# Two 1024-column adds of GpSimd issued as eight adds of 256 columns, in a transformer block on one core

### Which function is being tuned?

```python
# attention
q = elu(x @ Wq.T + bq) + 1;  k = elu(x @ Wk.T + bk) + 1;  v = x @ Wv.T + bv   # 16 heads of 16
KV = einsum('bhsd,bhsm->bhmd', k, v)
Z = 1 / (einsum('bhsd,bhd->bhs', q, k.sum(axis=2)) + 1e-6)
attn = einsum('bhsd,bhmd,bhs->bshm', q, KV, Z) @ Wo.T + bo
x = layernorm(x + attn)
# feed-forward
h = layer_norm(x, ln1_g, ln1_b) @ ternary(w1).T + b1      # 256 -> 1024
h = layer_norm(gelu(h), ln2_g, ln2_b) @ ternary(w2).T + b2  # 1024 -> 256
x = layernorm(x + h)
```

### What does the change do?

Both adds are issued once for each of the four tiles of 256 columns, in place of once over 1024 columns with a broadcast operand. The semaphore of the first is raised by the last of its four adds, that of the second by each of its four, so its waits are for four times the count.

```diff
             def rows_plus_bo(h):
 
                 pool.wait_ge(x_loaded[h.par], 16 * (h.n // 2 + 1) + 16 * h.lap)
-                pool.tensor_tensor(x_bo[:, h.par], x_in[:, h.par], bo_all[:, None, :].to_broadcast([P, NT, E]),
-                                   ALU.add).then_inc(x_bo_made, 1)
+                for t in range(NT):
+                    rows = pool.tensor_tensor(x_bo[:, h.par, t], x_in[:, h.par, t], bo_all[:], ALU.add)
+                rows.then_inc(x_bo_made, 1)
...
                 pool.wait_ge(x1_made, h.at(NT, NT))
-                pool.tensor_tensor(x1_e[:, h.par], x1_e[:, h.par], e_all[:, None, :].to_broadcast([P, NT, E]),
-                                   ALU.add).then_inc(x1_e_made, 1)
+                for t in range(NT):
+                    pool.tensor_tensor(x1_e[:, h.par, t], x1_e[:, h.par, t], e_all[:],
+                                       ALU.add).then_inc(x1_e_made, 1)
...
-                    pool.wait_ge(x1_e_made, h.at(1, 0))
+                    pool.wait_ge(x1_e_made, h.at(NT, 0))
...
-            pool.wait_ge(x1_e_made, a.n)
+            pool.wait_ge(x1_e_made, NT * a.n)
...
-            pool.wait_ge(x1_e_made, NH)
+            pool.wait_ge(x1_e_made, NT * NH)
...
-            dve.wait_ge(x1_e_made, NH)
+            dve.wait_ge(x1_e_made, NT * NH)
```

### What does the profiler show before the change?

One profiled execution on the slowest core, in us unless ns is written; L12 is line 12 of the kernel. 1 busy time (PEld: TensorE's weight loads), 2 busy tenths in 40 slices (PEclk: granted clock), 3 DMA queues, 4 the chain that ended last, 5 costly groups with the idle time before them and its releaser, 6 DMA issues.

```text
span 692.4 us, 12674 instructions
## 1 busy us (share of the span) xinstructions
PE 647.3 (93%) x4055; PEld 549.6 (79%) x4055; DVE 564.5 (82%) x1390; ACT 389.2 (56%) x674; POOL 358.8 (52%) x460
## 2 busy tenths in 40 slices
PE   6998899999999999999999999999999999988795
PEld 4776678787887878788788878878887878977685
DVE  6676577889898789987898798987899787978887
ACT  4544557647574764658376574847566574704461
POOL 3104106249193755829374572928366391874763
PEclk9999999999999999999999999999999999999799
DMA  8100000001000010100000010000001000000002
GB/s 285 43 2 30 1 1 1 30 3 38 23 32 30 6 55 0 61 0 30 30 30 31 0 61 0 30 30 30 30 0 62 1 1 31 1 32 1 22 9 92
DMA packets 7678, 20.72 MB, mean 30 GB/s; under 512 B 704, under 2 KB 3168, under 8 KB 7648
## 3 DMA queue, kind: packets, MB, share of 16 engines
q1 hardware_dynamic: 7636, 20.33, 8.0%
q10 hardware_dynamic: 12, 0.00, 0.0%
HBM read 11.94 MB, written 8.39 MB: 29 GB/s over the span
## 4 chain that ended last, share of the span: by engine, by line
PE 64%; DVE 20%; issue 10%; ACT 3%; POOL 1%; DMA 1%; SPq 1%; DVEq 0%; ACTq 0%; POOLq 0%
PE M L528 14%; PE T L499 11%; PE M L604 10%; DVE g_lo L1138 9%; PE F L586 8%; PE M L565 7%; PE state L541 4%; DVE st L1064 4%; PE F L516 4%; PE M L530 3%; PE T L555 2%; ACT g_hi L872 2%; DVE xt_lo L1001 2%; DVE attn L1056 1%; DMA b_all<-in_L_ffn_b 1%
## 5 line engine op out<-in xcount | busy, mean ns | idle before, releaser
L1138 DVE SCALAR_TENSOR_TENSOR g_lo<-g,vec,g_hi 128x512 fp32r<-128x512 f32 x128 | 151.4, 1185 | 30.3 <-ACT g_hi L872 29.9
L867 ACT ACTIVATE g<-F,b_all,step 128x512 f32<-128x512 f32 x128 | 99.7, 779 | 87.0 <-PE F L586 86.6
L429 POOL TENSOR_TENSOR r<-var,minus_half 128x4 f32<-128x4 f32 x16 | 16.7, 1047 | 220.7 <-DVE var L1096 220.7
L604 PE MATMUL M<-w_t,g_hi 128*128 128x256 f32 x496 | 126.6, 291 | 2.9 <-DVE g_lo L1138 2.9
L604 PE MATMUL M<-w_t,g_lo 128*128 128x256 f32 x496 | 123.5, 286 | 0.0
L854 ACT ACTIVATE v_sb<-M 128x256 f32<-128x256 f32 x64 | 24.6, 385 | 152.4 <-PE M L530 152.4
L586 PE MATMUL F<-at_hi,w_t 128*128 128x512 f32 x256 | 109.1, 426 | 0.0
L586 PE MATMUL F<-at_lo,w_t 128*128 128x512 f32 x256 | 102.1, 399 | 0.0
L604 PEld LDWEIGHTS M<-w_t,g_hi 128*128 128x128 f32 x496 | 95.4, 192 | 4.6 <-DVE g_lo L1138 3.3
L604 PEld LDWEIGHTS M<-w_t,g_lo 128*128 128x128 f32 x496 | 95.1, 192 | 1.1
L1064 DVE BATCH_NORM_STATS2 st<-T 128x6 f32<-128x512 f32 x128 | 87.5, 687 | 10.1 <-PE T L499 10.1
(11 more groups left out here) (159 smaller groups left out, 1530.4 us busy)
## 6 DMA issues: line engine op xcount, KB each, us to landing
x_in<-in_L_attn_hidden_states SPq DMA_DIRECT2D x16, 512.0 KB, 3.3
out<-y SPq DMA_DIRECT2D x15, 512.0 KB, 2.6
g<-in_L_ffn_w SPq DMA_DIRECT2D x2, 1024.0 KB, 8.7
out<-y SPq DMA_DIRECT2D x2, 256.0 KB, 2.0
y<-in_L_attn_Wq SPq DMA_DIRECT2D x1, 256.0 KB, 2.7
z<-in_L_attn_Wk SPq DMA_DIRECT2D x1, 256.0 KB, 4.5
attn<-in_L_attn_Wv SPq DMA_DIRECT2D x1, 256.0 KB, 4.7
y<-in_L_attn_Wo SPq DMA_DIRECT2D x1, 256.0 KB, 10.5
```

The source lines that it names most:

```text
L604: mm = pe.matmul(rows[:, 0:E], part[:, h.par, j, t * P:t * P + P], w2_t[:, j], start=(j == 0 and part is g_hi), stop=(j == HC - 1 and part ...
L867: act.activation(g[:, j], F[bank][:], ACT.Gelu, scale=step[:, 0:1], bias=b1_all[:, j:j + 1]).then_inc(gelu_made, 1)
L1138: dve.scalar_tensor_tensor(g_lo[:, h.par, j], g[:, j], vcol("g2", j), f32(g_hi[:, h.par, j]), ALU.mult, ALU.subtract).then_inc(g_lo_made, 1)
```

### How fast was the old version?

| | |
|---|---|
| time, median of 3 (lowest to highest) | 693.12 us (692.5 to 695.46) |
| profiled execution, span | 692.4 us |
| TensorE matmul busy | 647.3 us (93%) |
| VectorE busy | 564.5 us (82%) |
| ScalarE busy | 389.2 us (56%) |
| GpSimd busy | 358.8 us (52%), 460 instructions |
| mean granted TensorE clock | 0.981 |
| chain that ended last | TensorE 64%, VectorE 20%, issue 10%, ScalarE 3%, GpSimd 1% |
| add of x and bo (L373) | x16, 44.0 us, mean 2752 ns |
| add of e (L444) | x16, 41.5 us, mean 2597 ns |
| g_lo on VectorE (L1138) | x128, 151.4 us, mean 1185 ns |
| GpSimd idle before L429, for VectorE's var (L1096) | 220.7 us |

### Did it help?

Run time went down by 3.3%.

The changed kernel takes 670.64 us (669.65 to 671.45) against 693.09 us: 22.5 us less, a ratio of 0.9667 with a 95% interval of 0.9647 to 0.9688. The profiled execution has a span of 668.4 us against 692.4 us. The lines of the changed kernel lie one or two further down: L374 is the add of the output bias, L446 the add of e, L1140 g_lo, L430 the first r of a half.

A forecast was written before the change was run, and what follows sets the result against it. TensorE, 93% busy, was taken to set the pace, stopping mainly for VectorE. Attn waits of 9.6 us nearly gone, part of 3.5 us too, less some losses: about 8 us saved, so 685 us, range 679 to 692.

The forecast's parts named there:

- The holds themselves: VectorE's g_lo passes beside the two GpSimd adds: each expected to lose 0.3 to 0.6 us in place of 1.5.
- most of what VectorE gains beside the add of the output bias: First g_lo place of each half: VectorE gains about 1 us, most of it lost waiting for ScalarE.
- the adds grow by 0.5 us each: GpSimd's two adds per half: cut in four, each gets some 0.5 us longer, in GpSimd's idle time.
- the term of the repeated halves: TensorE's waits over 13 halves: attn's 9.6 us nearly gone, part of xt_lo's 3.5 us too; about 8 us saved.
- The other side: Other passes wait behind pieces, the gain becomes a ScalarE wait, six more GpSimd instructions delay mean rows: 695 us; slower 0.06.

### Why the gain was foreseen and its size was not

**Main cause.** While a GpSimd add with two inputs in SBUF runs, a VectorE pass with two inputs in SBUF (g_lo) cannot go ahead. Whole adds of 1024 columns made two g_lo passes of each half take 2.21 and 2.27 us where one that nothing disturbs takes 0.75; with pieces of 256 columns they take 1.26 and 1.30 us, as VectorE gets in behind the piece that is running. What counts is the length of one piece: with pieces of 1024, 512 and 256 elements the longest g_lo pass was 2.88, 1.88 and 1.32 us, and the kernel took 693.4, 679.9 and 670.6 us. Pieces of 256 cut by columns, which kept the broadcast operand, gave 1.33 and 671.3 us. With the adds all but left out it took 663.9 us. The Trainium skill, page "SBUF — State Buffer", section "SBUF: two separate sides", says that VectorE and GpSimd share one pair of SBUF ports as "an exclusive lock, not a bandwidth split", held for the whole instruction; by that rule the wait ends with the instruction, and the traces agree: three held passes ended 0.54 to 0.55 us behind the end of their add (321.13 and 320.59, 328.98 and 328.43, and, with only the add of the output bias in pieces, 328.84 and 328.30). So did every g_lo pass of over 1.15 us, 42 in the kernel before and 48 in the changed one: 0.54 to 0.55 us behind the end of the two-input GpSimd instruction that was running when it started, or that started at most 0.04 us later.

**The holds themselves** were foreseen: a loss of 0.3 to 0.6 us for each held pass in place of 1.5. Measured were 0.51, 0.51 and 0.55 us in one half (passes of 1.26, 1.26 and 1.30 us). That most of what VectorE gains beside the add of the output bias would be lost waiting for ScalarE was about half right: of 0.96 us, 0.54 went into the wait for g_hi in one half and 0.43 in the next, and 0.42 and 0.53 stayed. That the adds grow by 0.5 us each was too low (2.75 to 3.7, 2.60 to 3.7 us), with no cost that the runs show: GpSimd still waits 192.2 us for VectorE's variances, where it waited 220.7.

**What failed is the term of the repeated halves.** The prediction took the waits that the profile lists for TensorE as all that there was to gain: those for the attention step, 9.6 us over 13 halves or 0.74 us a half, nearly gone, and a part of the 3.5 us for xt_lo, about 8 us in all. The listed waits fell by about as much, from 9.6 to 5.1 us (so those for the attention step were only halved) and from 3.5 to 0.3 us. But the twelve repeated halves alone gave 15.6 us (480.60 to 465.01), 1.30 a half. The stretches, before and after (us, then busy time and instructions of TensorE's matmuls, its weight loads, VectorE, ScalarE and GpSimd, granted clock, DMA share, GB/s):

```profile
102.74:583.34 480.60, 467.10 (x2978) 399.15 (x2977) 407.37 (x993) 292.10 (x504) 275.33 (x340) 1.00 0.07 24
```
```profile
98.39:563.40 465.01, 460.90 (x2978) 399.11 (x2977) 386.65 (x993) 291.60 (x504) 282.60 (x413) 1.00 0.07 25
```

TensorE's idle time fell from 13.5 to 4.1 us, and the same matmuls at the same clock were busy for 6.2 us less, a part of the gain that stands in no wait (the ends of matmuls are modelled in the profile, so this split is rough).

From the first long add on VectorE has hardly an idle moment, and the attention division stands behind its queue of work; TensorE waits for that. A half became shorter by just as much as VectorE reached the attention step earlier. Counted from GpSimd's first r of the half, its den pass, the first of the attention division, began at 27.02 and 26.98 us before, and at 25.34 and 26.02 us after: 1.68 and 0.96 us earlier, and these two halves became 1.67 and 0.96 us shorter. It goes no further than 38.33 us: with the adds all but left out den begins at 25.26 us, and TensorE, without a wait, sets the length of the half.

Two things made the list of waits read too low. It counts the gap and not all that it costs: from the start of the last attention matmuls (tiles 2 and 3) to the matmul behind them, 1.97 us passed with the wait and 1.03 without it, 0.94 us for a gap of 0.75. TensorE before:

```profile
329.64 0.73 PE L555 MATMUL T<-kv,q_t 128*128 128x136 f32 x4 [0.16 <-DVE st L1064]
331.13 0.73 PE L555 MATMUL T<-kv,q_t 128*128 128x136 f32 x4 [0.75 <-DVE attn L1056]
331.61 0.48 PE L528 MATMUL M<-wkv_hi,xt_hi 128*128 128x512 f32 x1
```

and in a half of 38.33 us of the changed kernel:

```profile
279.49 1.28 PE L557 MATMUL T<-kv,q_t 128*128 128x136 f32 x8
280.52 0.48 PE L530 MATMUL M<-wkv_hi,xt_hi 128*128 128x512 f32 x1
```

And smaller gaps ahead of it, in the transposes of the GELU output and in front of the attention matmuls of tile 2, added 0.33 and about 0.35 us a half, more than the sum allowed for them.

**What was left out of the sum** are the ends of the kernel: the first half gave 4.2 us and the part behind the fourteenth half 4.1. In the first half a g_lo pass stood 2.68 us beside the add of e and takes 1.03 us now, and TensorE is 1.66 us ahead at the next transposes. Another 1.37 us of that half lie ahead of that, between the end of the add of the output bias and the start of the add of e, in 16 matmuls that wait for neither add; they ran partly at the lower of TensorE's two clock levels, 1.2 and 2.4 GHz, before (mean granted clock 0.79 from 64 to 72 us) and at the higher one now (1.00). About 1.6 us more lie behind the hold, at 0.79 from 80 to 88 us, and 0.4 us of it all is given back at the attention matmuls, where TensorE, now early, waits. A second profile of the kernel before has the same low stretches. They were absent in all four kernels with the add of e in pieces (by tiles, by columns, in pieces of 512, and this add alone), and there again, at nearly the same places, where only the bias add was cut. With both adds all but left out there were such stretches too, at other places (0.79 from 16 to 24, 40 to 48 and 68 to 76 us). That the one at 80 us follows from TensorE's wait behind the hold fits this and is not shown; why the one at 64 us, ahead of the add of e, comes and goes with it stays open. In the last part the holds and the low stretches were not taken apart.

**The two cuts need each other.** With the bias add alone in pieces the kernel took 689.7 us, with the add of e alone 682.8: gains of 3.6 and 10.6 us against 693.4, together 14.2 of the 22.5. In the twelve halves they gave 2.9 and 5.3 us, together 8.2 of 15.6. With the bias add alone cut, VectorE came earlier and ran into the start of the whole add of e in every second half: a g_lo pass that had taken 2.27 us took 2.93. With the add of e alone cut, VectorE came late from the whole bias add and met two of its pieces, 1.31 and 1.32 us, in every half. For the add of e alone 674 to 680 us had been expected, from parts read off the two traces as if they could be added; that missed for this reason.

**The other side**, 695 us by passes that stand behind the pieces as long as before and by GpSimd's longer program, did not come about: no g_lo pass took longer than 1.32 us.

### What carries over to other kernels?

Where VectorE paces a stage and its passes with two SBUF inputs take longer than their shape does elsewhere in the same trace, look in GpSimd's timeline for a long two-input pass at that moment: cutting it costs an idle GpSimd some 0.14 us per further instruction and gives VectorE a place to get in. Read the gain from how much earlier the pacing engine reaches the step that TensorE waits for, and over all stages, as TensorE's rows of waits were too low for that here. Cut all such passes of one stage together, since a single cut may only move VectorE against the next whole one.

### What did the runs show that was not expected?

- A gap of TensorE cost more than its length: 0.94 us for a gap of 0.75.
- g_lo passes beside GpSimd's passes with one tensor input (y1 scaled and shifted into x1_e, four of 0.56 to 0.76 us each) took 0.73 to 0.98 us, so they lost at most 0.24 us. The held ones ended just as far behind it, 0.53 to 0.54 us (326.17 us against 325.64 in the kernel before), so such a pass holds VectorE up as well and only is short. It also goes the other way round: GpSimd's pass over y that began at 329.55 us, just behind a g_lo pass of 329.52 (0.73 us), took 1.12 us where its neighbours take 0.55. But a g_lo pass that began at 310.72 us in the changed kernel, inside GpSimd's r of 4 columns (310.33 to 311.34), still took 0.75 us, so not every GpSimd instruction holds one up for its whole length. No run was made for this.
- Cutting an undisturbed add of 1024 columns in four made it 2.79 us instead of 2.38 (the third bias add of the prologue's halves), 0.14 us for each further instruction; beside VectorE's passes it was 3.7 us.
- The granted clock was 0.79 in the same early stretches in two executions of the kernel before, and 1.00 there in a kernel whose program is the same up to 78 us (the add of e alone in pieces).
